# Tokens sorted by residue, re-listed engine orders, and causal masks of the exponents added by TensorE

**Profile.** One profiled execution on the slowest core, in us unless ns is written; L12 is line 12 of the kernel. 1 busy time (PEld: TensorE's weight loads), 2 busy tenths in 40 slices (PEclk: granted clock), 3 DMA queues, 4 the chain that ended last, 5 costly groups with the idle time before them and its releaser, 6 DMA issues.

```text
span 562.2 us, 7630 instructions; the slowest of 8 cores (552.6 to 562.2 us)
## 1 busy us (share of the span) xinstructions
PE 460.2 (82%) x2652; PEld 308.5 (55%) x2652; DVE 327.5 (58%) x712; ACT 263.0 (47%) x483; POOL 135.8 (24%) x147
## 2 busy tenths in 40 slices
...
GB/s 216 132 131 228 100 77 218 232 112 187 96 131 89 203 217 130 188 37 187 2 1 2 28 221 146 1 0 2 17 149 214 17 0 2 0 18 2 1 19 37
DMA packets 32645, 53.29 MB, mean 95 GB/s; under 512 B 5536, under 2 KB 12000, under 8 KB 32512
## 3 DMA queue, kind: packets, MB, share of 16 engines
...
HBM read 33.76 MB, written 22.25 MB: 100 GB/s over the span
## 4 chain that ended last, share of the span: by engine, by line
PE 58%; DVE 21%; ACT 12%; issue 5%; POOL 2%; DMA 1%; DVEq 0%; POOLq 0%; ACTq 0%
PE ps L604 52%; DVE MX L1061 4%; PE ps L631 3%; PE ps L617 3%; ACT PR L1325 3%; DVE XN L980 2%; DVE stats L972 1%; POOL rstd L1407 1%; ACT other L1350 1%; DVE QK L1071 1%; DMA X<-in_L_attn_x 1%; ACT other L1248 1%; ACT L1325 1%; DVE other L990 1%; DVE MX L1055 1%
## 5 line engine op out<-in xcount | busy, mean ns | idle before, releaser
L604 PE MATMUL ps<-QK 64*128 64x256 f32 (+5 forms) x692 | 87.6, 361 | 23.7 <-ACT PR L1325 10.9
L604 PEld LDWEIGHTS ps<-QK 64*128 64x128 f32 x692 | 55.8, 193 | 61.8 <-issue 27.0
L1407 POOL TENSOR_TENSOR rstd<-var,neg_half 128x2 f32<-128x2 f32 (+1 forms) x34 | 25.2, 742 | 230.2 <-DVE var L965 222.5
L1325 ACT ACTIVATE PR<-ps 128x1024 f32<-128x1024 f32 (+3 forms) x74 | 65.6, 935 | 30.5 <-PE ps L604 29.9
L604 PE MATMUL ps<-XT,first 128*128 128x256 f32 x192 | 54.7, 438 | 13.2 <-DVE XT L991 11.0
L1061 DVE TENSOR_REDUCE MX<-ps 128x2 f32<-128x256 f32 (+2 forms) x64 | 48.9, 817 | 24.0 <-PE ps L604 24.0
L604 PEld LDWEIGHTS ps<-XT,first 128*128 128x128 f32 x192 | 40.8, 220 | 22.8 <-issue 15.0
L604 PE MATMUL ps<-other,first 128*128 128x256 f32 x144 | 43.1, 419 | 4.5 <-ACT other L1254 3.0
L1055 DVE TENSOR_REDUCE MX<-ps 128x2 f32<-128x1024 f32 (+6 forms) x32 | 27.5, 903 | 28.4 <-PE ps L604 26.9
L631 PE MATMUL ps<-ident,XN 128*128 128x128 f32 x112 | 21.0, 327 | 22.8 <-DVE XN L980 22.1
L1452 POOL TENSOR_SCALAR_AFFINE_SELECT PR<-PR 128x512 f32<-128x512 f32 (+1 forms) x24 | 19.8, 825 | 72.5 <-ACT PR L1325 72.5
...
## 6 DMA issues: line engine op xcount, KB each, us to landing
...
```

The costliest lines, as they stand in the source:

```text
L604: return pe.matmul(dst, lhsT, rhs, start=start, stop=stop, skip_group_check=True)
L1325: freed(act.activation(PR[0:m, tile_of((s, q, g, r)), 2 * pair:2 * pair + 2, lo:T], ps[0:m, b:b + 2, 0:T - lo], ACT.Exp, scale=SCALE[s]), ...
L1407: pool.tensor_tensor(rstd[:, q, own], var[:, q, own], neg_half[:, own], ALU.pow).then_inc(rstd_ready.sem, 1)
```

**Starting point.**

| what | value |
|---|---|
| time, median of 3 runs | 561.25 us (561.02 to 568.34) |
| profiled execution: its time / span of its slowest core | 564.17 us / 562.2 us |
| spans of the 8 cores | 552.6 to 562.2 us |
| mean granted TensorE clock, by core | 0.914 to 0.927 |
| PE / PEld busy | 460.2 us (82%) / 308.5 us (55%) |
| DVE / ACT / POOL busy | 327.5 (58%) / 263.0 (47%) / 135.8 us (24%) |
| share of the chain that ended last | PE 58%, DVE 21%, ACT 12%, issue 5%, POOL 2% |

**Task.**

```python
# A, C: x += 0.5 * coupling_ffn(layernorm(x))       (3 cycles; elementwise twist)
# D, F: x += 0.5 * l1_ffn(layernorm(x))
# B: x += attn(layernorm(x)), 16 heads, head size 16 + 32 rotary
scores = jnp.einsum('bhqd,bhkd->bhqk', q, k) * scale
scores = jnp.where(causal[None, None], scores, -jnp.inf)
out = jnp.einsum('bhqk,bhkd->bhqd', jax.nn.softmax(scores, axis=-1), v)
# E: STRIDES = [1, 1, 2, 2, 2, 2, 4, 4, 4, 4, 8, 8, 8, 8, 16, 16]
k_s, v_s = k[:, h, ::stride, :], v[:, h, ::stride, :]
attn = jax.nn.softmax(jnp.einsum('bqd,bkd->bqk', q[:, h], k_s) * scale, axis=-1)
out_h = jnp.einsum('bqk,bkd->bqd', attn, v_s)       # then layernorm, relu ffn, layernorm
```

**Patch.**

1. The masks of stage B's exponents: GpSimd's `affine_select` over PR goes, and with it the semaphore `masked`. Into each diagonal block of the transposed scores TensorE adds a mask in PSUM, before the exponents, by four more 64-row bf16 products for each key tile and pair of heads: 4 key tiles x 2 pairs x 4 groups x 2 sequences x 4 = 256 products of 64 or 128 columns. The sum now waits for ScalarE's exponents themselves. The constant `mask_turned` is made at the start.
2. The tokens of stage E: ScalarE writes XT with the tokens sorted by their number modulo 4, so the keys of a stride are contiguous (strides 1, 2, 4) or at a quarter of the former step (8, 16). ScalarE's copy of the sums puts the queries back in order.
3. The four orders are new. GpSimd's has no `exp.B` steps left.

```diff
 def tile_of_keys(columns, stride, t):
+    n = columns.shape[1] // 4
     if stride > 4:
-        return columns[:, ::stride]
-    return columns[:, (0, 2, 1, 3)[t]::4]
+        return columns[:, 0:n:stride // 4]
+    own = (0, 2, 1, 3)[t]
+    return columns[:, n * own:n * own + n]
...
+                    pool.affine_select(out=mask_turned[half], in_=mask_turned[half], compare_op=ALU.is_ge,
+                                       fill=MASKED, base=-P // 2, pattern=[[1, P]],
+                                       channel_multiplier=-1).then_inc(const_pool, 1)
...
                                 parts = [(dst.rearrange("p (a b c) -> p a b c", a=2, b=2),
-                                          XT[:, q, f, :].rearrange("p (c b a) -> p a b c", a=2, b=2))]
+                                          XT[:, q, f, :].rearrange("p (b a c) -> p a b c", a=2, b=2))]
                             else:
-                                parts = [(dst[:, at:at + T // step], XT[:, q, f, 0:T:step])
+                                parts = [(dst[:, at:at + T // step], XT[:, q, f, 0:P:step // 4])
...
                                     last = mm(dst[:, n, at:at + T - q0], QK[row, b, kt * P:(kt + 1) * P], QK[row, a, q0:T],
-                                              (a, b) == parts[0], (a, b) == parts[-1])
+                                              (a, b) == parts[0], s == "E" and (a, b) == parts[-1])
+                            if s == "B":
+                                for low in range(2):
+                                    for n in range(2):
+                                        last = mm(dst[:, n, at:at + (1 + low) * (P // 2)],
+                                                  ident_twice[head_rows(n), (1 - low) * (P // 2):(1 - low) * (P // 2) + P],
+                                                  mask_turned[head_rows(n), (1 - low) * (P // 2):P], False, low == 1)
...
-                    if s == "B":
-                        pe.wait_ge(masked.sem, masked.at(q, g, r))
                     for pair in (0, 1):
-                        if s == "E" and r < tiles[4 * g + 2 * pair]:
+                        if s == "B" or r < tiles[4 * g + 2 * pair]:
                             read_out(pe, "exp", s, q, g, r, pair)
...
-                    if s in ("B", "D", "E", "F"):
+                    if s == "E":
+                        n = HALF // 4
+                        own = XT[:, q].rearrange("p f (r c) -> p f c r", r=4)[:, :, n * h:n * h + n]
+                        last = act.activation(own, src.rearrange("p f (c r) -> p f c r", r=4), ACT.Copy)
+                    if s in ("B", "D", "F"):
...
-                    freed(act.activation(AO[:, q, :], src, ACT.Copy), "sum", s, q, g)
+                    dst = AO[:, q, :]
+                    if s == "E":
+                        dst, src = dst.rearrange("p (c r) -> p c r", r=4), src.rearrange("p (r c) -> p c r", r=4)
+                    freed(act.activation(dst, src, ACT.Copy), "sum", s, q, g)
...
-                def causal(q, g, r):
-
-                    for pair in (0, 1):
-                        read_out(pool, "exp", "B", q, g, r, pair)
-                    lo, parts = exp_rounds("B", g, T)[r]
-                    n = len(parts)
-                    p = PR[:, tile_of(("B", q, g, r)), :, lo:lo + n * P].rearrange("p j (b k) -> p j b k", b=n)
-                    pool.affine_select(out=p, in_=p, compare_op=ALU.is_ge, fill=0.0, base=0,
-                                       pattern=[[0, 4], [0, n], [1, P]], channel_multiplier=-1).then_inc(masked.sem, 1)
...
-                    elif name == "exp" and a[0] == "B":
-                        causal(*a[1:])
```

More of the change, by code:

```diff
@@ L42 @@
 ORDER_PE = """
[L43 to L82, removed]
@@ L83 @@
-1:relu.F.1.0 1:xt.F.0 1:relu.F.0.0 1:xt.F.1 1:relu.F.1.1 1:inner.F.0 1:inner.F.1 1:relu.F.0.3 1:mout.F.0 1:relu.F.1.2
-1:relu.F.1.3 1:mout.F.1
+0:xt.A.1 0:xt.A.0 0:h1.A.0.1 0:gc.A.0 0:h1.A.0.0 0:gc.A.1 0:h2.A.0.1 0:h2.A.0.0 0:gc.A.2 0:h3.A.0.1 0:h3.A.0.0
+0:tf.A.0.1 0:tf.A.0.0 0:h1.A.1.1 0:h1.A.1.0 0:h2.A.1.1 0:h2.A.1.0 0:h3.A.1.1 0:h3.A.1.0 0:tf.A.1.1 0:tf.A.1.0 1:xt.A.0
+0:h1.A.2.0 0:h1.A.2.1 0:h2.A.2.0 0:h2.A.2.1 0:h3.A.2.0 0:h3.A.2.1 0:tf.A.2.0 0:tf.A.2.1 1:h1.A.0.0 0:back.A.0 1:xt.A.1
+1:h1.A.0.1 0:back.A.1 1:h2.A.0.0 1:h3.A.0.0 1:gc.A.0 1:h2.A.0.1 1:gc.A.1 0:xt.B.1 0:xt.B.0 1:h3.A.0.1 1:gc.A.2
@@ new lines @@
+0:latent.B 0:kvt.B 1:tf.A.0.1 0:content.B.0 0:turn.B.0.k 0:v.B 0:turn.B.0.q 1:tf.A.0.0 0:turn.B.1.k 1:h1.A.1.0
+0:turn.B.1.q 1:h2.A.1.0 0:max.B.0.0 1:h1.A.1.1 0:max.B.0.1 1:h2.A.1.1 1:h3.A.1.0 0:max.B.0.2 1:tf.A.1.0 1:h3.A.1.1
+1:tf.A.1.1 0:shift.B.0 0:content.B.1 0:exp.B.0.0 0:turn.B.2.k 0:turn.B.2.q 0:max.B.1.0 1:h1.A.2.1 0:exp.B.0.1
+1:h1.A.2.0 0:max.B.1.1 0:sum.B.0.0 1:h2.A.2.1 1:h2.A.2.0 0:max.B.1.2 1:h3.A.2.0 0:sum.B.0.1 1:h3.A.2.1 1:tf.A.2.0
+0:shift.B.1 1:tf.A.2.1 0:exp.B.0.2 0:turn.B.3.k 1:back.A.1 0:exp.B.1.0 0:sum.B.0.2 0:exp.B.1.1 1:back.A.0 0:divide.B.0
@@ new lines @@
+0:max.B.2.0 0:sum.B.1.0 0:sum.B.1.1 0:exp.B.1.2 0:max.B.2.1 0:turn.B.3.q 1:xt.B.1 0:max.B.2.2 0:sum.B.1.2 0:shift.B.2
+1:xt.B.0 0:exp.B.2.0 0:divide.B.1 1:latent.B 0:sum.B.2.0 0:exp.B.2.1 0:exp.B.2.2 1:kvt.B 0:max.B.3.0 0:sum.B.2.1
+1:turn.B.0.q 0:sum.B.2.2 0:max.B.3.1 0:divide.B.2 1:content.B.0 0:max.B.3.2 1:turn.B.0.k 0:shift.B.3 1:turn.B.1.k
+0:exp.B.3.0 0:exp.B.3.1 0:sum.B.3.0 0:exp.B.3.2 0:sum.B.3.1 0:sum.B.3.2 1:v.B 0:divide.B.3 1:turn.B.1.q 0:att.B.0
+0:att.B.1 1:max.B.0.0 0:proj.B.1 1:max.B.0.1 0:proj.B.0 1:max.B.0.2 1:content.B.1 1:shift.B.0 0:xt.C.1 1:turn.B.2.k
@@ new lines @@
+1:exp.B.0.0 0:xt.C.0 1:max.B.1.0 0:h1.C.0.1 1:max.B.1.1 0:h2.C.0.1 0:gc.C.0 1:exp.B.0.1 1:turn.B.2.q 0:gc.C.1
+1:max.B.1.2 1:sum.B.0.0 0:gc.C.2 0:h3.C.0.1 0:h1.C.0.0 1:exp.B.0.2 1:shift.B.1 0:tf.C.0.1 1:sum.B.0.1 0:h2.C.0.0
+1:turn.B.3.k 1:exp.B.1.0 1:sum.B.0.2 0:h1.C.1.1 0:h3.C.0.0 1:max.B.2.0 1:turn.B.3.q 0:tf.C.0.0 0:h2.C.1.1 1:max.B.2.1
+1:sum.B.1.0 1:exp.B.1.1 1:exp.B.1.2 0:h3.C.1.1 0:h1.C.1.0 1:divide.B.0 1:max.B.2.2 1:sum.B.1.1 0:tf.C.1.1 1:shift.B.2
+0:h2.C.1.0 1:sum.B.1.2 0:h3.C.1.0 1:exp.B.2.0 0:tf.C.1.0 0:h1.C.2.1 1:max.B.3.0 0:h1.C.2.0 0:h2.C.2.1 1:max.B.3.1
@@ new lines @@
+1:divide.B.1 0:h2.C.2.0 0:h3.C.2.1 1:max.B.3.2 0:h3.C.2.0 0:tf.C.2.1 0:tf.C.2.0 0:relu.D.0.0 1:shift.B.3 1:exp.B.2.1
+0:back.C.1 1:sum.B.2.0 0:back.C.0 1:sum.B.2.1 0:relu.D.1.0 1:exp.B.2.2 1:exp.B.3.0 1:sum.B.2.2 0:relu.D.0.1 0:xt.D.1
+0:relu.D.1.1 1:exp.B.3.1 0:xt.D.0 0:inner.D.1 0:inner.D.0 1:sum.B.3.0 1:sum.B.3.1 1:divide.B.2 1:exp.B.3.2 1:sum.B.3.2
+0:relu.D.0.2 1:divide.B.3 1:att.B.0 0:relu.D.1.2 0:relu.D.1.3 0:relu.D.0.3 0:mout.D.0 0:mout.D.1 1:proj.B.0 1:att.B.1
+1:proj.B.1 0:xt.E.0 0:xt.E.1 0:content.E.1 1:xt.C.0 0:content.E.0 1:xt.C.1 1:h1.C.0.0 1:h1.C.0.1 1:gc.C.0 1:h2.C.0.1
@@ new lines @@
+1:gc.C.1 1:h3.C.0.1 1:h2.C.0.0 1:gc.C.2 1:tf.C.0.1 0:max.E.3.0 1:h3.C.0.0 0:shift.E.3 1:tf.C.0.0 0:max.E.2.0
+0:part.E.0 0:part.E.1 0:shift.E.2 0:exp.E.3.0 0:v.E 1:h1.C.1.1 1:h1.C.1.0 1:h2.C.1.1 0:sum.E.3.0 1:h3.C.1.1 1:h2.C.1.0
+1:tf.C.1.1 0:max.E.1.0 1:h3.C.1.0 1:tf.C.1.0 0:max.E.1.1 1:h1.C.2.1 0:max.E.0.0 0:shift.E.1 1:h1.C.2.0 1:h2.C.2.1
+0:max.E.0.1 1:h3.C.2.1 1:h2.C.2.0 1:tf.C.2.1 0:max.E.0.2 1:h3.C.2.0 1:tf.C.2.0 0:exp.E.1.0 1:back.C.1 1:back.C.0
+0:exp.E.2.0 0:divide.E.3 0:sum.E.2.0 0:max.E.0.3 1:xt.D.1 1:xt.D.0 1:relu.D.0.2 0:exp.E.1.1 1:inner.D.0 1:inner.D.1
@@ new lines @@
+0:sum.E.1.0 0:shift.E.0 0:divide.E.2 1:relu.D.0.0 1:relu.D.0.3 0:exp.E.0.0 1:relu.D.1.0 0:sum.E.1.1 0:exp.E.0.1
+1:relu.D.0.1 1:mout.D.0 1:relu.D.1.3 1:mout.D.1 1:relu.D.1.1 1:relu.D.1.2 0:exp.E.0.2 0:sum.E.0.0 0:sum.E.0.1
+0:exp.E.0.3 0:sum.E.0.2 0:divide.E.1 1:xt.E.0 1:xt.E.1 0:sum.E.0.3 1:content.E.1 1:part.E.0 0:divide.E.0 0:att.E.1
+0:att.E.0 1:part.E.1 0:proj.E.1 0:proj.E.0 1:content.E.0 1:v.E 1:max.E.3.0 1:shift.E.3 0:xt.E2.0 0:xt.E2.1 1:max.E.2.0
+0:up.0.0 1:exp.E.3.0 0:up.0.1 1:shift.E.2 0:up.0.2 1:exp.E.2.0 0:up.1.0 0:up.0.3 1:max.E.1.0 0:up.1.1 1:max.E.1.1
@@ new lines @@
+1:sum.E.3.0 1:max.E.0.0 1:shift.E.1 0:down.0 1:max.E.0.1 0:up.1.2 1:max.E.0.2 0:up.1.3 1:max.E.0.3 0:down.1
+1:exp.E.1.0 1:shift.E.0 1:divide.E.3 1:sum.E.2.0 1:exp.E.1.1 1:sum.E.1.0 1:exp.E.0.0 1:divide.E.2 1:sum.E.1.1
+1:exp.E.0.1 1:sum.E.0.0 1:exp.E.0.2 1:exp.E.0.3 0:xt.F.0 1:sum.E.0.1 0:relu.F.0.0 0:inner.F.0 0:xt.F.1 0:relu.F.1.1
+1:divide.E.1 0:relu.F.1.0 0:inner.F.1 0:relu.F.0.2 1:sum.E.0.2 1:sum.E.0.3 1:relu.F.0.2 1:divide.E.0 0:relu.F.0.3
+1:att.E.1 1:att.E.0 1:proj.E.1 0:mout.F.0 0:relu.F.0.1 1:proj.E.0 1:xt.E2.1 1:up.1.0 1:up.1.1 1:xt.E2.0 0:relu.F.1.3
@@ L85 @@
+0:relu.F.1.2 1:up.1.2 1:up.1.3 1:down.1 1:up.0.0 1:up.0.1 1:up.0.2 1:up.0.3 1:down.0 1:relu.F.1.1 1:xt.F.1 0:mout.F.1
+1:relu.F.0.0 1:inner.F.1 1:xt.F.0 1:relu.F.1.0 1:inner.F.0 1:relu.F.0.3 1:relu.F.0.1 1:relu.F.1.3 1:mout.F.0
+1:relu.F.1.2 1:mout.F.1
 """
 ORDER_DVE = """
-0:stats.A.1 0:normal.A.1 1:stats.A.0 0:stats.A.0 0:normal.A.0 0:prepare.A 1:stats.A.1 1:normal.A.0 0:mix.A.0.1
```

(42 more changed lines are left out.)

85 lines of the change are left out of this document (42 added, 43 removed).

**Estimate beforehand.** TensorE was taken to set the pace (busy 82% of the span, 58% of the chain of waits). Terms 4.5 - 3 - 3 gave about -1.5 us, the new orders a further -5 us: 555 us, range 543 to 566 us.

**After the run.** Faster: a run takes 5.9% less time than it did.

The changed kernel takes 530.62 us (median of 4 runs, 528.02 to 532.43). The ratio to the kernel before is 0.9412, with a 95% interval of 0.9309 to 0.9516: 5.9% faster, outside the forecast range of 543 to 566 us. The profiled execution took 532.43 us, with spans of 521.1 to 530.6 us on its eight cores (552.6 to 562.2 before). In some executions the cores of one die, or of both, have a lower clock and the time is some per cent longer (one of the kernel before took 582.10 us): the ratio leaves these out, and the median spans compared further down are those of the faster die.

What follows compares the result with a forecast made beforehand.

Steps and rivals of the forecast that it cites:

- My estimate is a further -5 us from that.: New orders, all engines: less of TensorE's 100 us idle time, mostly waits between dependent stages; worth a further -5 us.
- The selections, "about 3 us": Stage B: GpSimd's selections stand in the chain only three times, so their 19.8 us are worth about 3 us.
- The mask products, 64 groups of four at 0.07 us, 4.5 us: Stage B: 256 added mask products, 64 quartets at 0.07 us each, cost 4.5 us of TensorE's own time.
- The rival: Stage B: ScalarE waits out each quartet's 0.26 us, TensorE unfilled; 16.6 against 6 us saved, about 572 us; no separate chance.
- The sorted tokens, 3 us: Stage E: contiguous weight loads of the value stage save 2 to 4 us, taken as 3 us.

**Why the prediction was wrong.**

The main cause of the measured gain is the new orders, which the prediction gave 5 us. The spans given here are those of the median core, on the faster of a chip's two dies. Put alone into the kernel before, the new orders took it from 555.0 to 538.8 us (16.2 us). With the old orders put back alone, the changed kernel took 546.7 instead of 524.3 us (22.4 us, on two chips that differ by up to 2 us). In that last pair the instructions are the same but for two of ScalarE's table loads, and core 0's span differs by 24.9 us: 16.9 us are idle time of TensorE (99.9 to 83.0 us) and 8.0 us are busy time, in the main at a lower clock (mean 0.924 to 0.946).

- **The step that failed**: "My estimate is a further -5 us from that." The prediction saw 100 us of idle TensorE time and said that the orders could move more than its other terms together, which was right, but it took a small part of that time, from no row, with a range of about 11 us to either side. It also counted idle time alone. With the old orders a place of stage E had its clock granted at 0.65 of full speed over 10 us, and there eight products took 3.78 us instead of 1.99; with the new orders that place has less idle time and keeps the higher clock. One piece stood in the chain of the kernel before: a normalisation of VectorE that takes 0.41 us in the median took 6.66 us while GpSimd cleared buffers. With the new orders it runs before the clearing.
- **The selections, "about 3 us"**: mis-sized. The prediction priced GpSimd's selections by their three pieces in the chain of waits, 3.0 us together. Moving the masks to TensorE gained 4.4 us with the old orders (551.1 to 546.7) and 6.9 us with the new (531.2 to 524.3). With the estimated 4.5 us that the mask products cost, that is 9 and 11 us. With the selections kept under the new orders TensorE waited 7.5 us for them in stage B (2.0 us in the kernel before), and GpSimd's rotary sums, which share their queue, stood in the chain too. The prediction named that queue but put no price of its own on it.
- **The mask products, 64 groups of four at 0.07 us, 4.5 us**: the size held where it can be seen. With such a group the next product of scores starts 0.07 us later than without (median of 42 places on core 0, same orders). The rival, in which ScalarE waits out each group's 0.26 us and the kernel takes 572 us, did not come about.
- **The sorted tokens, 3 us**: priced by the weight loads of the value stage alone. With the old orders the sorting by itself gave 3.2 us, but that this meets the forecast is luck, as it is made up of other terms. The value loads fell from 327 to 227 ns in the mean there, and to 191 ns with the new orders, as forecast. Left out were the products of keys, which read XT at a stride (1.08 us each, sorted 0.59 us, at the higher clock), and ScalarE's copy, whose new stride was given nothing and took 1062 instead of 598 ns. With the new orders the same sorting is worth 7.6 us (538.8 to 531.2, masks on GpSimd) to 9.3 us (533.6 to 524.3, masks on TensorE).

So the masks and tokens, summed to 1.5 us in the prediction, gave about 8 us with the old orders (554.4 to 546.7). Added in this order, orders 16.2, tokens 7.6 and masks 6.9 us make 30.7 us of the median core's 555.0 to 524.3 (measured on three chips). Which of the moved steps give the orders' gain is open: cut in two, the lists give 9.0 us up to the end of stage D of the first and B of the second sequence, and 13.4 us behind it.
